# Token rows gathered by numbers worked out on TensorE, and 48 instead of 32 expert tiles kept in bfloat16

**Profile.** The page is one execution under the profiler, slowest core; times in us unless marked ns, Lnnn a source line. Parts: engine busy times, 40 slices in busy tenths (PEclk is TensorE's granted clock), DMA queues, the critical chain, the costliest instruction groups (busy, mean ns, idle before and its releaser), DMA issues.

```text
span 2119.2 us, 46753 instructions; the slowest of 8 cores (2088.9 to 2119.2 us)
## 1 busy us (share of the span) xinstructions
PE 1789.8 (84%) x17614; PEld 1204.4 (57%) x17813; DVE 930.0 (44%) x1713; ACT 954.3 (45%) x1554; POOL 196.9 (9%) x381
## 2 busy tenths in 40 slices
PE   1388999999998999999999889935679887886896
PEld 0244454444545666666666554424679887876443
DVE  3156321444324556555522216776734343332465
ACT  0123131222217998988998872327612222221232
POOL 1010100000000000000000000112111111110120
PEclk9999999999999999999999999965899999998898
DMA  9999934776538799898699983669598999986654
GB/s 190 174 202 230 204 78 99 175 159 126 115 78 238 216 225 235 233 227 227 223 300 345 110 144 121 210 198 244 135 189 171 202 185 193 183 164 223 242 179 159
DMA packets 143419, 400.16 MB, mean 189 GB/s; under 512 B 31312, under 2 KB 71248, under 8 KB 124368
## 3 DMA queue, kind: packets, MB, share of 16 engines
q0 software_dynamic: 44416, 158.91, 42.1%
q1 hardware_dynamic: 92000, 204.42, 31.6%
q10 hardware_dynamic: 6784, 33.82, 4.1%
HBM read 422.56 MB, written 117.19 MB: 255 GB/s over the span
## 4 chain that ended last, share of the span: by engine, by line
PE 70%; DMA 17%; DVE 5%; issue 5%; ACT 3%; POOL 1%; DVEq 0%; ACTq 0%; SPq 0%; POOLq 0%
PE ps L862 11%; PE p L789 10%; PE ps L901 10%; PE ps L779 10%; PE ps L904 8%; DMA eo<-eos 8%; PE p L754 5%; PE ps L1008 4%; DMA wm_bf<-wmod 3%; PE ps L1059 3%; PE p L1059 3%; DMA wv<-wv_t 2%; PE p L702 1%; PE p L716 1%; DMA xin<-xb 1%
## 5 line engine op out<-in xcount | busy, mean ns | idle before, releaser
L1556 ACT ACTIVATE pt<-ps,bias_g 128x1024 bf16<-128x1024 f32 x512 | 552.8, 1113 | 61.5 <-PE ps L779 57.8
L789 PEld LDWEIGHTS p<-vg,pt 128*128 128x128 bf16 x4096 | 273.1, 98 | 138.6 <-issue 33.0
L789 PE MATMUL p<-vg,pt 128*128 128x129 bf16 x4096 | 319.1, 221 | 11.6 <-DVE avs L1145 5.5
L779 PE MATMUL ps<-qu,kg 128*128 128x512 bf16 x917 | 283.3, 381 | 21.3 <-issue 9.2
L862 PE MATMUL ps<-wc,xt 128*128 128x128 bf16 x3840 | 247.6, 226 | 59.7 <-ACT eos L1612 39.7
L1438 DVE COPY wc<-wr 128x2048 bf16 x240 | 163.6, 694 | 262.2 <-PE ps L865 237.4
L862 PEld LDWEIGHTS ps<-wc,xt 128*128 128x128 bf16 x3840 | 238.8, 102 | 66.1 <-issue 65.9
L1612 ACT ACTIVATE eos<-ps 128x128 bf16<-128x128 f32 x368 | 98.3, 279 | 336.3 <-PE ps L865 252.4
L901 PE MATMUL ps<-hring,wk 128*128 128x512 bf16 x713 | 174.8, 385 | 3.6 <-ACT kst L1530 2.0
L904 PE MATMUL ps<-wv,hring 128*128 128x512 bf16 x749 | 170.2, 379 | 3.0 <-ACT vst L1537 1.4
L754 PE MATMUL p<-hown,wq 128*128 128x512 bf16 x507 | 163.0, 379 | 2.3 <-DVE qmx L1120 2.0
(11 more groups left out here) (246 smaller groups left out, 1954.9 us busy)
## 6 DMA issues: line engine op xcount, KB each, us to landing
wmf<-wmod SPq DMA_DIRECT2D x64, 1024.0 KB, 7.3
wr<-expert_w POOLq DMA_DIRECT2D x96, 512.0 KB, 15.1
xin<-xb SPq DMA_DIRECT2D x32, 1024.0 KB, 11.5
xs<-zero SPq DMA_DIRECT2D x8, 4096.0 KB, 36.6
wm_bf<-wmod POOLq DMA_DIRECT2D x32, 512.0 KB, 14.0
wbs<-expert_w POOLq DMA_DIRECT2D x32, 512.0 KB, 6.6
wr<-wbs POOLq DMA_DIRECT2D x32, 512.0 KB, 13.4
eo<-eos SPq DMA_DIRECT2D x40, 256.0 KB, 19.0
```

Of the source, the lines that this page charges most:

```text
L779: ins = pe.matmul(PS[:, u % 2 * 2 + i, :], kgs[gg % 2][:, kc * 128:(kc + 1) * 128], qu[:, n % 8, :], start=True, stop=True)
L789: ins = pe.matmul(P[qs // 2][:, qs % 2 * 129:qs % 2 * 129 + 129], pt[:, u % 3, i * 512 + qs * 128:i * 512 + (qs + 1) * 128], vgs[gg % 2][: ...
L1556: a.activation(pt[:, u % 3, :], PS[:, u % 2 * 2:(u % 2 + 1) * 2, :], AF.Exp, bias=bias_g[:, gg % 2:gg % 2 + 1], scale=float(1.0 / np.sqrt( ...
```

**Old kernel.**

| | before |
|---|---|
| median of 3 runs | 2121.22 us (2107.77 to 2267.52) |
| profiled execution | 2120.87 us, span of its slowest core 2119.2 us |
| PE busy | 1789.8 us (84%) |
| DVE busy, ACT busy | 930.0 us (44%), 954.3 us (45%) |
| mean granted TensorE clock of that core | 0.950 |
| software DMA queue | 158.91 MB, 42.1% of 16 engines' span |
| last projection tile to steady expert matmuls | about 1400 to 1520 us |
| expert chunks 1 to 15 | about 1520 to 1893 us |

**Task.**

```python
D, S, E, H, KV = 2048, 4096, 8, 16, 8               # x: [2, S, D] float32
sa, ca, ga, sb, cb, gb = split6(silu(c) @ wmod)      # per batch entry; |ga|, |gb| at least 0.25
h = layernorm(x) * (1 + ca) + sa
q, k, v = h @ wq.T, h @ wk.T, h @ wv.T               # 16 heads of 128, 8 KV heads
x = x + ga * (softmax(q @ k.T / sqrt(128)) @ v @ wo.T)
h = layernorm(x) * (1 + cb) + sb
top, idx = top_k(h @ router_w + router_b, 2);  w = softmax(top)
f = sum(w[i] * silu(h @ expert_w[idx[i]] + expert_b[idx[i]]) for i in range(2))
y = h + f @ proj_w + proj_b
x = x + gb * norm_w * y / sqrt(mean(y * y) + 1e-6)
```

**Change tried.** The table `xs` and its zeroing are gone. SyncE stores the normalized rows in token order to `us`. For each tile of 128 tokens VectorE splits a row's place in the old table into block and offset, makes two selectors (`rsel`, `asel`), and TensorE adds up, over all tiles, a 128 by 64 matrix whose entry is the number of the token that belongs at that offset of that block. GpSimd gathers all 23 blocks from `us` by these numbers. Two memsets move from VectorE to GpSimd, eight weight tiles are loaded ahead of the gathers, and `h2` is laid out tile by tile. Of the 128 weight tiles 48 are converted, experts 0, 3 and 6 of each chunk: 32 in the K and V stage as before, 16 in the attention from iteration 22 on, ahead of the load of `wo`.

```diff
-NCV = 32
+NCV = 48
+NCV_KV = 32
+CONVERTED = (0, 3, 6)
...
-                    if gg >= 5 and part == 3:
-
-                        sp.wait_ge(s_con, 1)
-                        for e in range(4 * (gg - 5), 4 * (gg - 4)):
-                            sp.dma_start(out=bass.AP(xs, e * T * D, [[D, 128], [128 * D, 8], [1, D]]),
-                                         in_=zero[:, :].unsqueeze(1).to_broadcast([128, 8, D])).then_inc(s_z, 16)
...
+            def store_rows(tc):
+                sp.wait_ge(s_u2, tc + 1)
+                sp.dma_start(out=bass.AP(us, tc * 128 * D, [[D, 128], [1, D]]),
+                             in_=u_tile(tc)).then_inc(s_us[tc % 4], 16)
 
             for tc in range(8):
+                if tc > 0:
+                    store_rows(tc - 1)
...
-            for b in range(E):
-                if b >= 4:
-                    sp.wait_ge(s_gf[b % 4], 16)
-                if b >= NSTG:
-                    sp.wait_ge(s_gq, 4 * (b - NSTG + 1))
-                sp.dma_start(out=stg[:, b % NSTG, :],
-                             in_=bass.AP(xs, b * T * D, [[D, 128], [1, D]])).then_inc(s_gf[b % 4], 16)
 
...
             def convert(c):
                 g.dma_start(out=bass.AP(wbs, c * 128 * WBW, [[WBW, 128], [1, DC * EC]]),
-                            in_=bass.AP(expert_w, 4 * c * 128 * DC * EC,
+                            in_=bass.AP(expert_w, (8 * (c // 3) + CONVERTED[c % 3]) * 128 * DC * EC,
                                         [[DC * EC, 128], [1, DC * EC]])).then_inc(s_cv, 16)
 
-            for c in range(NCV):
-                g.wait_ge(s_kvev, 37 + 80 * c // NCV)
+            for c in range(NCV_KV):
+                g.wait_ge(s_kvev, 37 + 80 * c // NCV_KV)
                 convert(c)
             g.wait_ge(s_kg, 64)
 
             def routing_constants():
...
+            for c in range(NCV_KV, NCV):
+                g.wait_ge(s_av, 22 * STEPS + 5 * (c - NCV_KV))
+                convert(c)
...
+                if w % 8 in CONVERTED:
+                    c = 3 * (w // 8) + CONVERTED.index(w % 8)
+                    src = bass.AP(wbs, c * 128 * WBW, [[WBW, 128], [1, DC * EC]])
                 else:
...
-            def load_further(j):
-                b = E + j
-                g.wait_ge(s_gq, 4 * (b - NSTG + 1))
-                g.indirect_dma_start(out=stg[:, b % NSTG, :], out_offset=None, in_=xs[:, :],
-                                     in_offset=bass.IndirectOffsetOnAxis(ap=gidx[:, j:j + 1], axis=0),
+            def load_rows(b):
+                if b >= NSTG:
+                    g.wait_ge(s_gq, 4 * (b - NSTG + 1))
+                g.indirect_dma_start(out=stg[:, b % NSTG, :], out_offset=None, in_=us[:, :],
+                                     in_offset=bass.IndirectOffsetOnAxis(ap=gidx[:, b:b + 1], axis=0),
                                      ).then_inc(s_gl[b % NSTG], 16)
 
 
-            g.wait_ge(s_z, 128)
-            for tc in range(8):
-                if tc == 6:
-                    for w in range(3):
-                        load_weights(w)
-                g.wait_ge(s_pos, tc + 1)
-                for i in range(2):
-                    g.indirect_dma_start(out=xs[:, :],
-                                         out_offset=bass.IndirectOffsetOnAxis(ap=posi[:, tc, i:i + 1], axis=0),
-                                         in_=u_tile(tc), in_offset=None).then_inc(s_sc[tc % 4], 16)
+            g.wait_ge(s_cv, 16 * (NCV + 8))
+            g.wait_ge(s_x2, 24)
+            for w in (3, 4):
+                load_weights(w)
+            g.wait_ge(s_x2, 32)
+            for w in (0, 1, 2, 5, 6, 7):
+                load_weights(w)
+            g.memset(ebc[:, :], 0.0).then_inc(s_ebz, 1)
+            g.wait_ge(s_u2, 8)
+            g.memset(oneh[:, :, :], 0.0).then_inc(s_ebz, 1)
 
             for i in range(4):
-                g.wait_ge(s_sc[i], 64)
-            g.wait_ge(s_hs, 128)
+                g.wait_ge(s_us[i], 32)
+            g.wait_ge(s_hs[0], 96)
             g.wait_ge(s_gi, 1)
-            g.wait_ge(s_gf[3], 16)
-            for w in range(3, 14):
+            for b in range(E):
+                load_rows(b)
+            g.wait_ge(s_hs[1], 32)
+            g.wait_ge(s_gi, 2)
+            for w in range(8, 14):
                 load_weights(w)
-                if w >= 8:
-                    for j in range(3 * (w - 8), min(NOV, 3 * (w - 7))):
-                        load_further(j)
+                for b in range(E + 3 * (w - 8), min(NBK, E + 3 * (w - 7))):
+                    load_rows(b)
             for w in range(14, NCH * E):
                 load_weights(w)
 
...
+            def row_ids(n):
+
+                pe.wait_ge(s_ro, n + 1)
+                for i in range(2):
+                    for part in range(2):
+                        ins = pe.matmul(P[3][:, 0:64], rsel[:, n % 2, i, :], asel[:, n % 2, i, part, :],
+                                        start=(n == 0 and i == 0 and part == 0),
+                                        stop=(n == 7 and i == 1 and part == 1))
...
             def place(t):
 
                 v.wait_ge(s_rk, t + 1)
-                then(v.scalar_tensor_tensor(posx[:, 2, :], ecol[:, :], float(T), P[3][:, 8 * t:8 * t + 8],
-                                            ALU.mult, ALU.add))
+                v.scalar_tensor_tensor(posx[:, 2, :], ecol[:, :], float(T), P[2][:, 64 + 8 * t:72 + 8 * t],
+                                       ALU.mult, ALU.add).then_inc(s_pr, 1)
+                v.wait_ge(s_pr, t + 1)
                 for i in range(2):
                     ins = v.tensor_mul(posx[:, i, :], oh[:, t, i, :], posx[:, 2, :])
                 then(ins)
                 then(v.reduce_sum(posf[:, t, :], posx[:, 0:2, :], AX))
-                v.tensor_copy(posi[:, t, :], posf[:, t, :]).then_inc(s_pos, 1)
+                ins = v.tensor_copy(posi[:, :], posf[:, t, :])
+                ins.then_inc(s_pos, 1)
+                v.wait_ge(s_pos, t + 1)
+                v.tensor_scalar(ari[:, 0, :], posi[:, :], 7, None, ALU.logical_shift_right)
+                then(v.tensor_scalar(ari[:, 1, :], posi[:, :], 127, None, ALU.bitwise_and))
+                then(v.tensor_copy(arf[:, :, :], ari[:, :, :]))
+                if t >= 2:
+                    v.wait_ge(s_id, t - 1)
+                for i in range(2):
+                    v.tensor_scalar(rsel[:, t % 2, i, :], iota[:, :], arf[:, 1, i:i + 1], None, ALU.is_equal)
+                    v.tensor_scalar(asel[:, t % 2, i, 0, :], iota[:, 0:64], arf[:, 0, i:i + 1], pcol[:, 0:1],
+                                    ALU.is_equal, ALU.mult)
+                    ins = v.tensor_scalar(asel[:, t % 2, i, 1, :], iota[:, 0:64], arf[:, 0, i:i + 1],
+                                          float(128 * t), ALU.is_equal, ALU.mult)
+                ins.then_inc(s_ro, 1)
...
+            def first_blocks():
+
+                v.wait_ge(s_rk, 9)
+                v.tensor_copy(cnt[:, 0, :], P[2][:, 128:136])
+                v.wait_ge(s_id, 8)
+                then(v.tensor_copy(idf[:, :], P[3][:, 0:64]))
+                v.tensor_copy(gidx[:, 0:E], idf[:, :].rearrange("p (e k) -> p e k", e=E)[:, :, 0]).then_inc(s_gi, 1)
+
...
+                then(v.tensor_scalar(jv[:, 3, :], jv[:, 3, :], float(E * T - 128), 1.0 / 128.0, ALU.min, ALU.mult))
+                then(v.tensor_tensor(pick[:, :, :], iota[:, 0:64].unsqueeze(1).to_broadcast([128, NOV, 64]),
+                                     jv[:, 3, :].unsqueeze(2).to_broadcast([128, NOV, 64]), ALU.is_equal))
+                then(v.tensor_mul(pick[:, :, :], pick[:, :, :],
+                                  idf[:, :].unsqueeze(1).to_broadcast([128, NOV, 64])))
+                then(v.reduce_sum(jv[:, 1, :], pick[:, :, :], AX))
+                v.tensor_copy(gidx[:, E:NBK], jv[:, 1, :]).then_inc(s_gi, 1)
 
...
-            v.memset(ebc[:, :], 0.0)
-            then(v.memset(oneh[:, :, :], 0.0))
+            place(5)
             choose(6)
-            place(5)
             place(6)
             choose(7)
             place(7)
+            first_blocks()
             further_blocks()
             ring_offsets()
             expert_biases()
```

More of the change, by code:

```diff
@@ L105, in build_program @@
     rows = nc.dram_tensor("rows", [2, D], F32, kind="Internal")
-    xs = nc.dram_tensor("xs", [E * T, D], BF16, kind="Internal")
+    us = nc.dram_tensor("us", [T, D], BF16, kind="Internal")
     h2s = nc.dram_tensor("h2s", [8, 128, DC * 128], BF16, kind="Internal")
@@ L144, in build_program @@
     jc = at("jc", [128, NOV, E], F32, 82 * KB)
-    jrow = at("jrow", [128, NOV], F32, 82 * KB + 512)
-    cring = at("cring", [1, NCH, NOV], F32, 83 * KB)
-    zero = at("zero", [128, D], BF16, 168 * KB)
+    jrow = at("jrow", [128, NOV], F32, 82 * KB + 480)
+    iota = at("iota", [128, 128], F32, 82 * KB + 544)
+    cring = at("cring", [1, NCH, NOV], F32, 83 * KB + 32)
+    rsel = at("rsel", [128, 2, 2, 128], BF16, 80 * KB)
+    asel = at("asel", [128, 2, 2, 2, 64], BF16, 84 * KB)
```

(100 more changed lines are left out.)

**Predicted.** The prediction took the attention as bound by a busy Tensor engine, the expert stage largely by its weight-loading queue, and the gap by VectorE's routing work. From 2121 us it took 15 and 6, giving 2100 us, range 2070 to 2124.

**Outcome.** Run time went down by 0.91%.

The changed kernel takes 2103.18 us (median of 12 runs, 2097.32 to 2233.49) where the kernel before takes 2128.01 us beside it (median of 12, 2107.77 to 2267.52). The ratio is 0.9909, 95% interval [0.9884, 0.9934]: faster by 0.9%. The upper ends of the two ranges are runs in which one die ran at a lower clock; the ratios, and the single times given further down, leave them out. The forecast was 2100 us, 1.0% under the 2121 us that it started from.

A forecast was written before the change was run, and what follows sets the result against it.

The forecast's parts named there:

- time goes by bytes read: Expert stage weight loads: an unconverted tile takes 3.3 us of transfer and a converted one half.
- The rival of an equal price for both: Expert stage: a converted tile costs as much as an unconverted one; with VectorE's longer tail, 2135 us; no separate chance given.
- the expert stage, 15 us forecast: Expert stage: 13 to 15 further converted tiles loaded there, about 23 us less to transfer, 15 us of it gained.
- the attention does not move: Attention: Tensor engine busy in nearly every slice; removed zero stores and added conversions only fill transfer queues beside it.
- the gap between the output projection and the experts: Output projection to experts: one gather replaces two DRAM trips, VectorE loses 2 us, earlier tiles gain 8; net 6 gained.
- VectorE's first eviction would come 2 us later: Gap before the experts: longer placements and pick tiles move VectorE's first eviction from 1438.7 to about 1441.
- the memsets moved to GpSimd would give back little: Routing tail before the experts: memsets leaving VectorE give back little, because VectorE then waited for logits.
- The 8 us expected from earlier weight tiles: Chunk 0: eight tiles instead of three loaded before the gathers free further blocks' gathers, ending it about 8 us earlier.

**Why the prediction was right, and which of its steps were wrong.**

The forecast was 2100 us, 1% faster, and the measured time was 2103.18 us, 0.9% faster. Two of its steps held, and three misses partly cancelled, so that the total came out this close is in part luck: the stages add up to 14.9 us less on the mean of the cores, where the forecast had 21.

**The main cause of the gain** is 16 more expert tiles read as bfloat16: the expert stage after chunk 0 shrank from 419.0 to 395.1 us. With 32 converted tiles and all the rest of the change in place it took 417.5 us, and the kernel 1.0019 of the time before, [0.9966, 1.0071]. With 48 converted tiles and nothing else of the change it took 385.8 us. Three further kernels with 48 converted tiles, measured beside the one with 32, took 387.8 to 390.9 us there, so the 16 tiles are worth between 22 and 30 us.

**What each half is worth.** The gather by TensorE gives nothing by itself, yet the gain needs it. Conversions in the attention beside the table's zero stores made TensorE wait 63.3 us for K and V of the last group, and the kernel took 2133 to 2137 us. Without the table the same conversions cost 6.7 us of attention (617.4 to 624.1) and win 22.4 us in the experts (417.5 to 395.1).

**Right: time goes by bytes read.** The forecast took a converted tile for half an unconverted one and found 3.3 us for the latter. With the new mix of tiles it comes to 3.25 us, and single packets of 4,096 bytes took 322 ns or 159 ns, the short ones 21.8% of all before and 32.5% now. The rival of an equal price for both is out: the number of tiles did not change, and yet the stage went from 417.5 to 395.1 us with 16 more of them converted and the rest of the change in place. Nor is it their spacing: with the converted tiles moved next to each other the stage took 388.5 us.

**Too small: the expert stage, 15 us forecast, 23.9 us measured.** The forecast counted 23 us less to transfer and let only part of it, 15 us, reach TensorE. The loading queue's packets took 17.7 us less of 16 engines in that stage (320.5 to 302.8, mean of the cores), so TensorE won more than the transfers did. Worked out on all cores, TensorE's idle time in that stage fell from 60.6 to 43.5 us, and the time at the lower clock level (1.2 GHz, granted 0.5) from 40.9 to 18.3 us. The second term was missing from the forecast: 22.6 us moved from half to full speed is worth up to 11 us. With 32 converted tiles both stayed where they were, 58.1 and 41.8 us.

**Wrong: "the attention does not move".** It lost 8.5 us. The forecast read the attention from TensorE's busy share in 53 us slices and took the transfers beside it for harmless. Two stores in 4-byte pieces, issued in iteration 26, run into the conversions, and TensorE stood still for 6.4 to 10.5 us once on every core. In the kernel before one core stood 13.6 us and the others at most 4.6. With those stores left out, and SyncE's wait for them, the attention took 609.7 us with the conversions in it, and no stop was over 0.4 us. With the conversions issued earlier the three iterations around the stores took 59.0 instead of 66.9 us, though the whole attention then took 649.3 us, for VectorE waited for other loads that came late beside them.

**Too large: the gap between the output projection and the experts, with chunk 0, 6 us forecast, 1.4 us measured.** The forecast rightly saw that VectorE and not the gather would end the gap: the rows arrive 7.5 us earlier, and then TensorE waits 11.2 us for VectorE, which still works on the routing. It said that VectorE's first eviction would come 2 us later; it came 4.7 us later, counted from the last projection matmul (45.7 to 50.4 us). The mis-sized term is VectorE's work ahead of it: the forecast let it end 8.5 us later, from 1432.5 to 1441, and it ended 11.0 us later (39.5 to 50.5 us behind that matmul, slowest cores). That the memsets moved to GpSimd would give back little was right: put back on VectorE they moved the first eviction by 1.1 us, since on GpSimd they held a 0.17 us cast for 4.2 us. The 8 us expected from earlier weight tiles came to 6.1 at most. Counted from VectorE's first eviction, the remaining evictions of chunk 0 took 74.5 us before and 68.4 us now (120.2 less 45.7, 118.8 less 50.4), a gain of 6.1 us, of which the later start takes 4.7. ScalarE's evictions began 7.5 us earlier in this stretch as well, so how much of the 6.1 us is due to the weight tiles is open.

**Not forecast:** 2.3 us in the output projection stage. They are also there with 32 converted tiles (134.2 us) and not with the conversions alone (130.0 us), so they belong to the gather's share of the change. Which part of it costs them was not tried.

The Trainium skill, SBUF — State Buffer, section "SBUF: two separate sides", says that GpSimd and a VectorE operation in a 2-port mode share a pair of ports under an exclusive lock, and that whoever comes second waits for the whole instruction. The trace agrees in that the cast began behind the first memset, at 1415.45 against 1415.28 us, and ended at 1419.66 us, just behind the second memset's end at 1419.62 us. It was held through both memsets and not one, and in which mode the cast ran no run here shows.

The Trainium skill, DMA: Bandwidth & Descriptors, section "Why small descriptors are slow (HBM only)", says that a DMA operation carries a fixed 32 bytes of descriptor metadata, and each packet a fixed overhead of about three cycles. The trace agrees in direction: 1,524 packets that moved 0.01 MB took 28.1% of 16 engines for 12 us, some 35 ns each on the mean, where a packet of 4,096 bytes took 159 ns, the shorter of its two common times. 2,048 numbers of 4 bytes took 104 us to land in the changed kernel, and in the 50 us around their issue the core's DMA moved 60 GB/s at a share of 1.05, and 153 GB/s without them.

**What to carry to other kernels.**

Freeing a queue and filling it again are one change and not two: measure each half alone before one is credited or dropped, since here neither half gained (1.0019 of the time before with the gather, about 1.4% slower with the conversions) and the two together gave 0.9%. Before background transfers are put under a stage that TensorE bounds, list every load and small store that this stage waits for in the same interval. Short waits can count twice, once as idle time and once as time at the lower clock: here 17.1 us less of the one came with 22.6 us less of the other. Work moved from VectorE to GpSimd is not free of itself: look whether a VectorE operation beside it got longer, as the cast did here.

**What the runs showed of the hardware that was not expected.**

- Beside two stores of 8 KB in 4-byte pieces TensorE stopped, though it waits for nothing that they write. It stood for 8.6 us on the slowest core while one instruction packet took 6.9 us instead of 1.1. On another core it was 10.5 us. The cause of the stop is open. The late fetch of instructions does not account for it on every core: on a third core TensorE stood for 7.3 us while the longest instruction packet around it took 1.4 us, and with 32 converted tiles seven of the eight cores had an instruction packet of 4.3 to 9.9 us around these stores and no core a stop over 4.7 us. The run without the stores shows only that they, or SyncE's wait for them, are needed for it.
- A cast of 128 by 2 elements took 4.2 us on all eight cores in every kernel that had the GpSimd memsets beside it, and 0.17 us with the same code and the memsets on VectorE.
- 16 conversions beside the zero stores raised a 256 KB load from at most 7.4 us to up to 115.9 us; without the zero stores it took at most 22.8 us beside the same conversions.
- Packets of 4,096 bytes that the loading queue writes took 322 to 324 ns or 159 ns, and the share of the short ones rose with that of the tiles read as bfloat16 (21.8% to 32.5% of packets, 25% to 37.5% of tiles). That the two times belong to the two kinds of tile is read from these shares.
- Expert stages with the same loads took 387.8 to 395.1 us in four kernels, so a difference of a few us in one stage of one execution says nothing.
